# Gate products of three sorting stages, made inside the layer norm ahead of each

### What does this kernel compute?

```python
def _layernorm(x, axis=-1, eps=1e-05):
    m = jnp.mean(x, axis=axis, keepdims=True)
    v = jnp.var(x, axis=axis, keepdims=True)
    return (x - m) / jnp.sqrt(v + eps)

# layer 0: two experts of 8 for each token
scores = jnp.einsum('bnd,ed->bne', x, expert_tokens)
_, topk_idx = jax.lax.top_k(scores, TOP_K)

# layer 1: two of 8, with weights
scores = jax.nn.softmax(x @ gate_w.T, axis=-1)
top_scores, sel = jax.lax.top_k(scores, K)

# layer 3: behind (x - mu) * rsqrt(var + EPS) * g + b, a gate of 8 columns
...
```

### What was edited?

The 16 gate products move from the head of the sorting stage to the end of TensorE's program in the layer norm ahead of it (stages n0, n1 and f2). There they wait chunk by chunk for the scaled values: four products as soon as VectorE has written a chunk, with the second of the two writes where the norm has gamma and beta. Their output bank and their order stay. The sort's VectorE program no longer waits for them by a semaphore, since the end of the layer norm's block stands between. The stage of layer 0 that waited for the small weights goes; TensorE waits for them in front of the first gate product.

```diff
-def await_small(kit, arrivals):
-    with Stage(kit, "small") as st:
-        block = st.block()
-
-        @block.sync
-        def _(sp):
-            sp.wait_ge(arrivals.small, 16)
...
-def layer_norm(kit, name, src, dst, square, stat, gamma=None, beta=None, fills=()):
+def layer_norm(kit, name, src, dst, square, stat, gamma=None, beta=None, fills=(), gate=None, loaded=None):
...
             for c in range(NC):
                 pe.wait_ge(squared, c + 1)
                 nc.tensor.matmul(kit.bank(4 + c), kit.c("mean"), kit.chunk(square, c), start=True, stop=True).then_inc(var_ready, 1)
+            if loaded is not None:
+                pe.wait_ge(loaded, 16)
+            if gate is not None:
+                for j in range(NT):
+                    if j % (NT // NC) == 0:
+                        pe.wait_ge(scaled, (1 if gamma is None else 2) * (j // (NT // NC) + 1))
+                    nc.tensor.matmul(kit.bank(0)[:, j * 8:(j + 1) * 8], kit.slot(dst)[:, j * P:(j + 1) * P], kit.w(gate), start=True, stop=True)
...
-def sort_tokens(kit, name, src, gate, bias, top, block_rows, n_blocks, work, tokens, places, block_experts, weights=None):
+def sort_tokens(kit, name, src, bias, top, block_rows, n_blocks, work, tokens, places, block_experts, weights=None):
...
-        logits, masks, own, ranks = map(st.sem, ("logits", "masks", "own", "ranks"))
+        masks, own, ranks = map(st.sem, ("masks", "own", "ranks"))
...
         def _(pe):
-            for j in range(NT):
-                last = nc.tensor.matmul(kit.bank(0)[:, j * N_E:(j + 1) * N_E], kit.slot(src)[:, j * P:(j + 1) * P],
-                                        kit.w(gate), start=True, stop=True)
-            last.then_inc(logits, 1)
             for j in range(NT):
                 nc.tensor.transpose(kit.bank(4 + j // 4)[:, (j % 4) * P:(j % 4 + 1) * P], kit.slot(src)[:, j * P:(j + 1) * P],
...
-            dve.wait_ge(logits, 1)
             raw = kit.bank(0)[:, 0:NT * N_E].rearrange("p (j n) -> p j n", n=N_E)
...
-    layer_norm(kit, "n0", X, XN, 7, 8)
-    await_small(kit, arrivals)
-    sort_tokens(kit, "r0", XN, "tokens", None, TOP0, ROWS0, BLOCKS0, ...)
+    layer_norm(kit, "n0", X, XN, 7, 8, gate="tokens", loaded=arrivals.small)
+    sort_tokens(kit, "r0", XN, None, TOP0, ROWS0, BLOCKS0, ...)
...
+    layer_norm(kit, "n1", X, XN, 3, 4, fills=attention_fills(kit, k_stack=5, values=9), gate="gate1")
...
+    layer_norm(kit, "f2", 17, 3, 6, 7, "ln2_g", "ln2_b", gate="gate3")
```

More of the change, by code:

```diff
@@ L2289, in layer0 @@
     start_rows(kit, arrivals, fill_dram, slots_dram)
-    layer_norm(kit, "n0", X, XN, 7, 8)
-    await_small(kit, arrivals)
-    sort_tokens(kit, "r0", XN, "tokens", None, TOP0, ROWS0, BLOCKS0, work=3, tokens=tokens, places=places, block_experts=block_experts)
+    layer_norm(kit, "n0", X, XN, 7, 8, gate="tokens", loaded=arrivals.small)
+    sort_tokens(kit, "r0", XN, None, TOP0, ROWS0, BLOCKS0, work=3, tokens=tokens, places=places, block_experts=block_experts)
     scan_inputs(kit, arrivals, tokens, places, slots_dram, [(slots1_dram, fill_dram, arrivals.filled1), (slots3_dram, fill3_dram, arrivals.filled3)], XN, low=9, delta=10, suffix=11, rows=15, stacked=14, rest=16, du=13, y=12)
@@ L2313, in layer1 @@
                  arrivals.scattered1, arrivals.experts[1], arrivals.rows1, arrivals.returned1)
-    layer_norm(kit, "n1", X, XN, 3, 4, fills=attention_fills(kit, k_stack=5, values=9))
-    sort_tokens(kit, "r1", XN, "gate1", None, TOP0, ROWS3, BLOCKS0, work=3, tokens=tokens, places=places, block_experts=block_experts,
+    layer_norm(kit, "n1", X, XN, 3, 4, fills=attention_fills(kit, k_stack=5, values=9), gate="gate1")
+    sort_tokens(kit, "r1", XN, None, TOP0, ROWS3, BLOCKS0, work=3, tokens=tokens, places=places, block_experts=block_experts,
                 weights=weights)
@@ L2355, in layer3 @@
     project(kit, "fo", [(17, "o3", 3, "bo3", XN)])
-    layer_norm(kit, "f2", 17, 3, 6, 7, "ln2_g", "ln2_b")
-    sort_tokens(kit, "r3", 3, "gate3", "gate_b3", 1, ROWS3, BLOCKS3, work=8, tokens=tokens, places=places, block_experts=block_experts)
+    layer_norm(kit, "f2", 17, 3, 6, 7, "ln2_g", "ln2_b", gate="gate3")
+    sort_tokens(kit, "r3", 3, "gate_b3", 1, ROWS3, BLOCKS3, work=8, tokens=tokens, places=places, block_experts=block_experts)
     wkv_inputs(kit, "w3", way, XN, xx=2, r=3, kk=4, v_in=5, g=6, w=7, v=8, mix=9, t0=14, t1=15)
```

### What does the profiler show before the change?

One profiled execution on the slowest core, in us unless ns is written; L12 is line 12 of the kernel. 1 busy time (PEld: TensorE's weight loads), 2 busy tenths in 40 slices (PEclk: granted clock), 3 DMA queues, 4 the chain that ended last, 5 costly groups with the idle time before them and its releaser, 6 DMA issues. The chain is left out here.

```text
span 1922.9 us, 31233 instructions
## 1 busy us (share of the span) xinstructions
PE 1611.1 (84%) x11260; PEld 832.3 (43%) x11260; DVE 1325.5 (69%) x1775; ACT 1061.0 (55%) x1852; POOL 514.6 (27%) x755
## 2 busy tenths in 40 slices
PE   5279999957899999796797997889999966795995
PEld 3068888833122222385475343212222232264773
DVE  3667677526899999554375554879999947486344
ACT  3568778533689999621332324479999941301223
POOL 0735455420334444162000001123333303000121
PEclk7689999986799999898797798689999978796898
DMA  5524454411422210273100000232220000100331
GB/s 217 170 88 159 151 162 154 133 50 17 51 38 40 38 26 17 57 215 98 37 1 1 0 0 0 33 39 31 32 32 11 9 3 22 49 0 4 91 121 53
DMA packets 74169, 117.87 MB, mean 61 GB/s; under 512 B 18976, under 2 KB 49696, under 8 KB 70464
## 3 DMA queue, kind: packets, MB, share of 16 engines
q1 hardware_dynamic: 59152, 98.52, 20.2%
q0 software_dynamic: 14656, 13.81, 2.4%
q10 hardware_dynamic: 208, 3.55, 0.4%
HBM read 84.21 MB, written 22.39 MB: 55 GB/s over the span
## 5 line engine op out<-in xcount | busy, mean ns | idle before, releaser
L1251 DVE TENSOR_REDUCE scratch<-psum 128x1 f32<-128x1024 f32 x512 | 586.6, 1213 | 23.8 <-PE psum L1150 23.5
L1327 ACT ACTIVATE slots<-psum 128x512 f32<-128x512 f32 x1024 | 557.0, 598 | 72.4 <-PE psum L1165 63.8
L1129 PE MATMUL psum<-slots 128*32 128x256 f32 x4096 | 332.1, 398 | 26.1 <-ACT slots L1137 26.1
L1150 PE MATMUL psum<-slots 48*128 48x512 bf16 x1024 | 330.6, 405 | 13.5 <-DMA slots<-experts 6.3
L1165 PE MATMUL psum<-slots 51*128 51x512 bf16 x1024 | 318.2, 392 | 0.1
L798 PE MATMUL psum<-slots,experts 128*128 128x256 f32 x920 | 210.0, 382 | 0.6 <-DVE slots L929 0.6
L1129 PEld LDWEIGHTS psum<-slots 128*32 128x32 f32 x4096 | 83.9, 108 | 249.9 <-ACT slots L1327 219.0
L798 PEld LDWEIGHTS psum<-slots,experts 128*128 128x128 f32 x920 | 174.3, 192 | 26.7 <-issue 1.4
L1218 POOL DMA_DIRECT2D slots<-scratch x256 | 146.2, 578 | 109.7 <-DVE scratch L1229 104.3
L1150 PEld LDWEIGHTS psum<-slots 48*128 48x128 bf16 x1024 | 57.8, 95 | 248.3 <-DVE scratch L1251 196.6
L2083 POOL DMA_INDIRECT results<-slots x76 | 72.7, 957 | 299.1 <-DVE slots L1942 235.7
(11 more groups left out here) (314 smaller groups left out, 2486.5 us busy)
## 6 DMA issues: line engine op xcount, KB each, us to landing
experts<-experts_in SPq DMA_DIRECT2D x23, 1026.0 KB, 5.0
experts<-experts_in SPq DMA_DIRECT2D x23, 384.0 KB, 3.7
experts<-experts_in SPq DMA_DIRECT2D x15, 578.0 KB, 4.0
slots<-slots SPq DMA_DIRECT2D x61, 129.0 KB, 3.0
experts<-experts_in SPq DMA_DIRECT2D x23, 320.0 KB, 4.9
slots<-experts SPq DMA_DIRECT2D x128, 48.0 KB
experts<-experts_in SPq DMA_DIRECT2D x23, 258.0 KB, 3.4
slots<-results SPq DMA_DIRECT2D x20, 256.0 KB, 4.2
```

The source lines that it names most:

```text
L1129: last = nc.tensor.matmul(kit.bank(7)[32 * j:32 * j + 32, 0:QUARTER], v[:, KT * b + t, h - h % 2:h - h % 2 + 2, :], probs[:, (2 * m + j // ...
L1150: last = nc.tensor.matmul(kit.bank(2 * (n % 2) + c), qs[rows, r, t * P:(t + 1) * P], ks[rows, r, c * CH:(c + 1) * CH], start=True, stop=True)
L1251: nc.vector.tensor_reduce(neg_max[:, g % 4, t:t + 1], wide_a(n), AX.X, ALU.max, negate=True).then_inc(maxed, 1)
L1327: nc.scalar.activation(probs[:, u % RING, :], bank_b(u), ACT.Exp, scale=scale).then_inc(exped, 1)
```

### How fast was the old version?

| what | value |
|---|---|
| median of 3 runs | 1917.18 us (1916.7 to 1917.38) |
| the profiled execution | 1924.78 us, its span 1922.9 us |
| TensorE matmul busy | 1611.1 us (84% of the span) |
| VectorE busy | 1325.5 us (69%) |
| ScalarE busy | 1061.0 us (55%) |
| GpSimd busy | 514.6 us (27%) |

### Faster or slower?

Run time went down by 0.65%.

| | before | after |
|---|---|---|
| median | 1916.12 us (1907.07 to 1925.43) | 1903.96 us (1897.42 to 1913.97) |
| ratio, 95% interval | | 0.9935 (0.992 to 0.995) |
| span of the profiled execution | 1922.9 us | 1895.8 us |

The ratio is 12.5 us of gain, with an interval of 9.6 to 15.3 us; the difference of the medians is 12.2 us. The two spans differ by 27.1 us. An execution's own time scatters by 6 to 10 us to either side of its kernel's median, so the two traces have to be compared stage by stage.

The account below looks back on a forecast made before the run. Each sort was taken as bound by one chain: VectorE's last scaling, block's end, gate products, VectorE's small steps. Gains of 19.16 - 3 x 1.3 = about 15.2 us plus 0.7 us, less 0.9 us, gave 1902.2 us, range 1899.0 to 1907.5.

Parts of the forecast that it names:

- VectorE's wait of 19.16 us for the products: Ahead of the three sorts: VectorE idle 6.81, 5.52 and 6.83 us for the gate products, on the binding chain.
- The overlap: In the three layer norms: gate products run behind the scaled chunks, only the last quarter left; about 15.2 us of gain.
- still fast behind the variance products: In the layer norms: TensorE fast at first, a quarter of the gate products about 0.9 us instead of 1.74 us.
- the rival in which TensorE is slow throughout: In the layer norms: each norm ends 4 x 1.74 us behind its first chunk; gain about 10 us, 1907 us.
- what is left behind the last chunk: In each layer norm: the last quarter of the products, 0.9 to 1.74 us, counted as 3 x 1.3 us.
- The 0.7 us for the removed wait stage: Ahead of the first sort: gap shortens from 1.05 us to about 0.32 us, 0.7 us more gain.
- The 0.9 us taken off for slower transposes and masks: Deduction from the 15.9 us gain for transposes and masks that meet a slower TensorE: 0.9 us.
- The feared loss of clock in the long attention stages: Long attention stages, some 800 us: less clock granted, 1% takes 8 us back; with slow products 1915 us.

### Why was the prediction right?

The kernel became 12.5 us faster (ratio 0.9935, 0.992 to 0.995); 1902.2 us were forecast, a gain of 15.0 us, with a range of 1899.0 to 1907.5 us; 1903.96 us were measured. The main cause is that most of the gate products now lie beside VectorE's scaling instead of behind it, close behind other products, where TensorE's clock is still full. The time from the last scaled chunk to the copy of the scores fell from 8.06, 6.04 and 7.33 us to 2.67, 1.50 and 2.31 us, and the three pairs of layer norm and sort from 95.7 to 81.1 us, 14.6 us less. With the terms as measured, the forecast's sum is 19.16 - 5.3 + 0.8 = 14.6 us too, and the measured gain's interval, 9.6 to 15.3 us, holds it. Two of its terms were off by 1.4 and 0.9 us, in opposite directions, so that the total came out closer than its parts; that is luck.

- The premise was that VectorE's wait of 19.16 us for the products lies on the path that sets the end. Shown: with the products made three times over in the old place the pairs took 39.8 us more and the whole kernel 38.8 us more (31 to 43 us).
- The overlap was taken to be the source of the gain. Shown: with all products moved into the layer norm but held until the last chunk was scaled, the pairs took 97.3 and 96.6 us in two traces, no less than before, and the ratio was 0.9995 (0.9969 to 1.0021) the second time. The first time it was 0.9963 (0.9941 to 0.9986); that difference was not found in any stage and stays open. In its own stages the move into another block, with one wait for all chunks, gains nothing.
- TensorE was expected to be still fast behind the variance products. It was: granted 1.00 for the first half of the products in the first norm, for all in the second and for three quarters in the third, where the old place had 0.50, 0.63 and 0.50. So the rival in which TensorE is slow throughout, with about 10 us of gain, did not come. The clock is part of what the early start gives, because products held until the last chunk was scaled came to a TensorE that had been idle for some 4 us and ran at 0.50. With the products left in the sort and TensorE merely kept at work until then, the pairs took 90.3 us, 5.3 us less than before. From there to the 81.1 us of the change it is another 9.3 us, 0.8 us of them from the removed wait stage; the rest is put down to the overlap itself by argument, since the clock isn't quite the same in the two and no run separates them. The Trainium skill, page "TensorE: Matmul & The Clock Gate", section "What's actually happening", says that the default state is throttled to 1.2 GHz and activity releases it to 2.4 GHz. The rows here agree in part: 0.50 behind 4.7 us of idle time and 1.00 behind the variance products, but also 0.50 to 0.53 through some 20 us of work without a pause, where the gate products were made three times over.
- The term that was mis-sized is what is left behind the last chunk: 3 x 1.3 = 3.9 us was put down, and it measured 2.29 + 1.11 + 1.92 = 5.3 us. In the first norm the clock fell already at the third chunk, so that the products ran 3.47 us for the last two chunks. When the unedited change was measured again, the clock of the traced execution stayed full there, which left 1.2 us less behind the last scaling; another 1.2 us came off in the same norm, where the mean products met the full clock earlier. The pairs took 78.6 us, and the gain was 17.0 us (ratio 0.9911, 0.9883 to 0.9939).
- The 0.7 us for the removed wait stage was right: the gap between the last work of the norm and the first sort went from 1.05 to 0.29 us.
- The 0.9 us taken off for slower transposes and masks was not paid. From the copy of the scores to the stage after the sort it was 36.52 us in sum before and 36.51 us after: the third sort lost 0.42 us there, the first won as much.
- The feared loss of clock in the long attention stages didn't come: 0.92 and 0.93 were granted there before, 0.93 and 0.94 after. All stages outside the pairs were together 12 us shorter in both traces after than in both before, but the medians leave no room for such a gain beside the pairs, and the profiled executions of the kernel before were 7 to 9 us above its medians. About 9 of the 12 us lie in stretches that differ by up to 4.9 us between two traces of one kernel. Of the differences above 1 us, only the spreading of layer 2's weights was there in both traces of the changed kernel and in no other, 16.8 against 19.0 us, at a granted clock of 0.64 against 0.50; why wasn't tested. How much of the rest, if any, is the change's doing stays open.

### What carries over to other kernels?

Where an engine's last results are wanted in pieces by another, start the consumer piece by piece; a move of the work alone, with one wait for all of it, can gain nothing. Look at the clock that the consumer will be granted at the new place: the same 16 products took 5.7 to 7.0 us behind a pause of some 4 us and 3.7 to 5.8 us where 512-column products had ended 0.5 to 1.3 us before. When executions of one kernel scatter by more than the effect, measure the effect in its own stages, and use the total only to see that it arrives.

### What did the runs show of the hardware that was not expected?

Dummy work made the kernel faster: four products whose results nobody reads, 3.6 us of TensorE, shortened the pairs of the last two sorts by 1.9 and 2.5 us: the gate products behind them were granted 1.00 and 0.87 where they had 0.63 and 0.50.

TensorE did not get its clock back by the gate products: made three times over they kept it busy without a pause for about 20 us in each sort, at a granted clock of 0.51, 0.53 and 0.50 (13.5, 13.9 and 13.7 us for two more sets, 6.7 to 7.0 us a set).

The moment at which the clock falls or rises differs between executions of one program: in the first norm of the changed kernel the last eight products took 3.47 us in one trace and 2 x 1.06 us in the other, and the mean products at the norm's head 6.51 and 5.30 us.
